# A two-layer graph network on one core: the order check and the tables of both edge stages made in pieces between the steps of the node projection

### Which function is being tuned?

```python
# x (6250, 512), src and dst (106250,) sorted by dst, edge_weight (106250,)
h = relu(layernorm(x))                                  # node projection:
xg = h @ W_gcn                                          #   (6250, 128)
msg = xg[src] * edge_weight[:, None]                    # first edge stage
x = x + (segment_sum(msg, dst) + b_gcn) @ W_fc.T + b_fc
h = relu(layernorm(x))
Q, K, V = h @ Wq, h @ Wk, h @ Wv                        # 8 heads of 64
score = exp(clip(einsum(K[src], Q[dst]) * scale, -5, 5))    # second edge stage
h_attn = segment_sum(V[src] * score, dst) / (segment_sum(score, dst) + 1e-6)
h = x + h_attn
out = x + batchnorm(h) * gamma + beta                   # over the nodes
```

### What does the change do?

The node projection now runs first, and its first 32 steps are unrolled (`peeled=8`). The order check, the tables of the first edge stage, the turned `W_fc` and the window tables are cut into pieces; each step of the projection on VectorE and on TensorE calls `tables(s)`, which does the piece of that step. Eight PSUM banks were used at once for the tables; now fifteen results pass in turn through banks 6 and 7, which the projection does not use, with two counting semaphores (`table_out`, `table_read`). The memset of `att` goes from VectorE to GpSimd. The load of `w_gcn` goes first, and the other loads are spread over the steps. The semaphores `vec_go`, `pe_go`, `sp_go`, `act_go` and `pool_go`, which are incremented and never waited for, become one, `go`.

```diff
@@ SyncE
+            sp.dma_start(w_gcn[:, :, :], W_gcn.rearrange("(k p) n -> p k n", p=P)).then_inc(gcn_in, 16)
+
+            def setup_loads(s):
+                if s == 0:
+                    sp.wait_ge(padded, 4)
+                    loads.append(load_chunks(sp, dst_raw, dst, E) + load_chunks(sp, next_raw, dst[1:E], E - 1)
+                                 + load_chunks(sp, src_raw, src, E) + load_chunks(sp, w_rows, edge_weight, E))
+                if s == 2:
...
+                if s in (4, 7, 10):
+                    i = (s - 4) // 3
+                    sp.dma_start(w_qkv[:, :, i * D:(i + 1) * D],
+                                 (Wq, Wk, Wv)[i].rearrange("(k p) n -> p k n", p=P)).then_inc(w_qkv_in, 16)
             def step0(turn, place):
+                if isinstance(turn, int):
+                    setup_loads(turn * RING + place)
@@ GpSimd, ahead of the wait for the stored rows
+            pool.wait_ge(windows_ready, 1)
+            nc.gpsimd.memset(att[:, 0:NW * HALF - 9 * NS], 0.0).then_inc(att_cleared, 1)
@@ VectorE
+            def read_table(j):
+                dve.wait_ge(table_out, j + 1)
+                return bank[:, 6 + j % 2, :]
+
+            def tables(s):
+                if s == 3:
+                    dve.wait_ge(edges_in, 16 * loads[0])
+                    nc.vector.tensor_tensor(falls, next_raw, dst_raw, ALU.is_lt).then_inc(order_counted, 1)
...
+                if s == 4:
+                    dve.wait_ge(order_summed, 1)
...
+                if s == 5:
+                    dve.wait_ge(edges_final, 1)
...
+                if s == 8:
+                    link(nc.vector.tensor_copy(chunk_of[:, 0:NS], read_table(0)[:, 0:NS]))
+                    dve.sem_inc(table_read, 1)
+                    for g in range(NG):
+                        last = nc.vector.tensor_scalar(first_selects[:, g, :], chunk_of[:, 0:NS], chunk_no[:, g:g + 1], None,
+                                                       ALU.is_equal)
+                    last.then_inc(selects_ready, 1)
...
+                if s in (11, 12):
+                    nc.vector.tensor_tensor(dst_in_block[:, :, s - 11], read_table(s - 10)[:, 0:NS], block_base[:, 0:NS],
+                                            ALU.subtract).then_inc(table_read, 1)
...
+                if s in (29, 30):
+                    low, high, reach = window_halves[s - 29]
+                    nc.vector.tensor_copy(rows_of[:, low:high], read_table(s - 16)[:, 0:high - low]).then_inc(table_read, 1)
+                if s == 30:
+                    dve.wait_ge(table_read, 15)
+                    dve.sem_inc(windows_ready, 1)
             def step0(turn, place):
                 node_stats(n0, turn, place)
+                if isinstance(turn, int):
+                    tables(turn * RING + place)
                 it = Item(turn, place, -4, NB)
...
-            run_steps(dve, NB, 0, 4, step0)
+            run_steps(dve, NB, 0, 4, step0, peeled=8)
-            nc.vector.memset(att[:, 0:NW * HALF - 9 * NS], 0.0).then_inc(windows_ready, 1)
@@ TensorE
+            def write_table(j):
+                if j >= 2:
+                    pe.wait_ge(table_read, j - 1)
+                return bank[:, 6 + j % 2, :]
+
+            def tables(s):
...
+                if s == 7:
+                    pe.wait_ge(later_ready, 1)
+                    to = write_table(0)
+                    for g in range(NG):
+                        last = nc.tensor.matmul(to[:, 0:NS], ones[:, :], first_later[:, g, :], start=(g == 0), stop=(g == NG - 1))
+                    last.then_inc(table_out, 1)
...
+                if 9 <= s < 15:
+                    rows, t = (dst_rows, src_rows, w_rows)[(s - 9) // 2], (s - 9) % 2
+                    to = write_table(s - 8)
+                    for g in range(NG):
+                        last = nc.tensor.matmul(to[:, 0:NS], rows[:, g, t * P:(t + 1) * P], first_selects[:, g, :],
+                                                start=(g == 0), stop=(g == NG - 1))
+                    last.then_inc(table_out, 1)
...
+                if 25 <= s < 29:
...
                     last.then_inc(n0.projected, 1)
+                if isinstance(turn, int):
+                    tables(turn * RING + place)
-            run_steps(pe, NB, 0, 2, step0)
+            run_steps(pe, NB, 0, 2, step0, peeled=8)
```

More of the change, by code:

```diff
@@ L319, in build_program @@
         edges_final = sem("edges_final")
+        gcn_in = sem("gcn_in")
         weights_in = sem("weights_in")
+        table_out = sem("table_out")
+        table_read = sem("table_read")
+        att_cleared = sem("att_cleared")
         padded = sem("padded")
@@ L547, in _ @@
         def _(sp):
[L549 to L558, removed]
+            sp.dma_start(w_gcn[:, :, :], W_gcn.rearrange("(k p) n -> p k n", p=P)).then_inc(gcn_in, 16)
[5 more added lines that the diff above has]
+                if s == 2:
+                    sp.dma_start(w_fc_rows, W_fc.rearrange("(k p) n -> p k n", p=P)).then_inc(weights_in, 16)
+                    sp.dma_start(b_gcn_col[:, :], b_gcn.rearrange("(p a) -> p a", a=1)).then_inc(weights_in, 16)
+                    sp.dma_start(bias_fc, b_fc.rearrange("(a n) -> a n", a=1).broadcast_to([P, D])).then_inc(weights_in, 16)
+                if s in (4, 7, 10):
+                    i = (s - 4) // 3
+                    sp.dma_start(w_qkv[:, :, i * D:(i + 1) * D],
+                                 (Wq, Wk, Wv)[i].rearrange("(k p) n -> p k n", p=P)).then_inc(w_qkv_in, 16)
             def step0(turn, place):
+                if isinstance(turn, int):
+                    setup_loads(turn * RING + place)
                 it = Item(turn, place, 3, NB)
@@ L586, in step1 @@
                     it.wait(sp, h1_ready)
-                    sp.sem_inc(sp_go, 1)
+                    sp.sem_inc(go, 1)
                     for w in range(2):
@@ L733, in gather0 @@
                 it.wait(pool, summed, back=LONG)
-                pool.sem_inc(pool_go, 1)
+                pool.sem_inc(go, 1)
                 for t in range(2):
@@ L827, in _ @@
             act.wait_ge(tables_ready, 1)
-            act.wait_ge(weights_in, 64)
+            act.wait_ge(weights_in, 48)
             def attention_rows(count):
                 act.wait_ge(kv_projected, count)
-                act.sem_inc(act_go, 1)
+                act.sem_inc(go, 1)
                 act.wait_ge(kv_free, count)
@@ L991, in _ @@
                 nc.vector.memset(tail_ones[half * WINDOW:half * WINDOW + WT, side], 1.0)
[L994 to L1009, removed]
+            block_row, same_row, ends_row = block_f[0:1, 0:NS], same_block[0:1, :], end_rows[0:1, 3, :]
@@ L1011, in last_dst @@
+            count_row, total_row, any_row = (end_rows[0:1, n, :] for n in range(3))
             def last_dst(t, n):
                 return dst_rows[:, :, t * P + P - 1:t * P + P].broadcast_to([P, NG, n])
[L1014 to L1047, removed]
-            link(nc.vector.scalar_tensor_tensor(ends_row, block_row, 1.0, ends_row, ALU.add, ALU.mult))
-            for i in range(1, GROUP):
-                n = len(range(i, NS, GROUP))
-                link(nc.vector.scalar_tensor_tensor(ends_row[:, i:NS:GROUP], ends_row[:, i:NS:GROUP], float(MODULUS ** i),
-                                                    ends_row[:, i - 1:i - 1 + (n - 1) * GROUP + 1:GROUP],
-                                                    ALU.mult, ALU.add))
@@ L1054, in _ @@
-            link(nc.vector.tensor_copy(finished[0:1, :], ends_row))
-            dve.wait_ge(tables_in_psum, 1)
-            for t in range(2):
-                nc.vector.tensor_tensor(dst_in_block[:, :, t], bank[:, 1 + t, 0:NS], block_base[:, 0:NS], ALU.subtract)
-                nc.vector.tensor_copy(first_rows[:, :, t], bank[:, 3 + t, 0:NS])
-                last = nc.vector.tensor_copy(weight_of[:, :, t], bank[:, 5 + t, 0:NS])
-            last.then_inc(tables_ready, 1)
-            dve.wait_ge(tables_ready, 1)
@@ L1094, in step0 @@
                     nc.vector.tensor_copy(xg_out[:, it.r, :], bank[:, 2 + it.r, 0:HID]).then_inc(n0.evacuated, 1)
-            run_steps(dve, NB, 0, 4, step0)
-            n = NW - 1
-            for t in range(2):
-                last = nc.vector.tensor_tensor(passed[:, t * NG:(t + 1) * NG, :], last_dst(t, n),
-                                               window_start.unsqueeze(1).broadcast_to([P, NG, n]), ALU.is_ge)
-            link(last)
-            link(nc.vector.tensor_reduce(blocks_passed, passed, AX.X, ALU.add))
@@ L1104, in _ @@
-            link(nc.vector.tensor_tensor(chunk_end, blocks_passed, tile_no, ALU.add))
-            for h, (low, high, reach) in enumerate(window_halves):
-                for j, g in enumerate(reach):
-                    for t in range(2):
-                        last = nc.vector.tensor_scalar(later[h][:, 2 * j + t, 0:high - low], slot_no[:, low:high],
-                                                       chunk_end[:, t * NG + g:t * NG + g + 1], None, ALU.is_gt)
```

(129 more changed lines are left out.)

150 lines of the change are left out of this document (119 added, 31 removed).

### What does the profiler show before the change?

The page is one execution under the profiler, slowest core; times in us unless marked ns, Lnnn a source line. Parts: engine busy times, 40 slices in busy tenths (PEclk is TensorE's granted clock), DMA queues, the critical chain, the costliest instruction groups (busy, mean ns, idle before and its releaser), DMA issues. The chain is left out here.

```text
span 3543.8 us, 71899 instructions
## 1 busy us (share of the span) xinstructions
PE 2723.6 (77%) x10748; PEld 1345.2 (38%) x10749; DVE 2476.8 (70%) x4728; ACT 1855.2 (52%) x7107; POOL 2334.5 (66%) x2872
## 2 busy tenths in 40 slices
PE   5757777777877778788888888888888888888650
PEld 3634444444444444333333333333333333333220
DVE  5664444454444444488888888888888888888989
ACT  2601212111211111388888888888888888888130
POOL 0147776677767677377777777777777777777435
PEclk9968898889888988999999999999999999999985
DMA  4413333334433334588888888888888888888528
GB/s 124 132 46 112 116 111 111 111 111 117 117 106 114 112 103 123 169 271 274 275 279 268 276 266 280 275 278 275 276 276 274 277 271 276 273 275 273 184 79 213
DMA packets 268026, 699.86 MB, mean 197 GB/s; under 512 B 41836, under 2 KB 88636, under 8 KB 267792
## 3 DMA queue, kind: packets, MB, share of 16 engines
q0 software_dynamic: 163328, 547.48, 49.0%
q1 hardware_dynamic: 104464, 150.31, 13.9%
HBM read 617.39 MB, written 80.24 MB: 197 GB/s over the span
## 5 line engine op out<-in xcount | busy, mean ns | idle before, releaser
L904 ACT ACTIVATE arena<-arena 128x64 f32<-128x64 f32 x5104 | 1269.1, 334 | 15.1
L736 POOL DMA_INDIRECT arena<-xg_rows,gather_rows x928 | 889.9, 959 | 528.7 <-issue 233.4
L748 POOL DMA_INDIRECT arena<-kv_rows,gather_rows x928 | 906.6, 977 | 499.7 <-issue 440.1
L1443 PE MATMUL bank<-arena 128*128 x1856 | 922.5, 620 | 310.6 <-DVE arena L1229 226.8
L1229 DVE TENSOR_TENSOR arena<-arena,bank 128x1024 f32<-128x1024 f32 x464 | 566.1, 1220 | 271.8 <-PE bank L1443 147.4
L1443 PEld LDWEIGHTS bank<-arena 128*128 128x128 f32 x1856 | 315.5, 189 | 743.3 <-issue 743.3
L1397 PE MATMUL bank<-arena 128*128 128x512 f32 x1176 | 549.3, 626 | 21.7 <-DVE arena L1175 14.5
L1242 DVE TENSOR_REDUCE arena<-arena 128x16 f32<-128x1024 f32 x464 | 561.5, 1210 | 0.0
L1182 DVE SCALAR_TENSOR_TENSOR arena<-arena,att,bank 128x128 f32<-128x128 f32 x464 | 159.4, 344 | 563.2 <-PE bank L1409 399.2
L1462 PE MATMUL bank<-arena 128*64 128x260 f32 x3712 | 517.8, 398 | 9.4 <-DVE att L1220 8.6
L1409 PE MATMUL bank<-arena 128*128 128x128 f32 x1856 | 344.4, 329 | 209.2 <-DVE arena L1182 150.5
(11 more groups left out here) (161 smaller groups left out, 1847.9 us busy)
## 6 DMA issues: line engine op xcount, KB each, us to landing
kv_rows<-arena SPq DMA_DIRECT2D x49, 512.0 KB
arena<-in_x_dram SPq DMA_DIRECT2D x96, 256.0 KB, 2.9
arena<-xg_rows,gather_rows POOLq DMA_INDIRECT x928
arena<-kv_rows,gather_rows POOLq DMA_INDIRECT x928
x_rows<-arena SPq DMA_DIRECT2D x98, 128.0 KB
h_rows<-arena SPq DMA_DIRECT2D x98, 128.0 KB
q_rows<-arena SPq DMA_DIRECT2D x49, 256.0 KB
arena<-q_rows SPq DMA_DIRECT2D x98, 128.0 KB
```

The lines of the kernel that those rows point to most:

```text
L736: pool.indirect_dma_start(out=xg_in[:, 2 * it.r + t, :], out_offset=None, in_=xg_dram, in_offset=bass.IndirectOffsetOnAxis(ap=gather_rows[ ...
L748: pool.indirect_dma_start(out=kv_in[:, it.r % RING, t, :], out_offset=None, in_=kv_dram, in_offset=bass.IndirectOffsetOnAxis(ap=gather_row ...
L904: last = nc.scalar.activation(message[:, it.r % RING, t, h, 0:DH], kv_in[:, it.r % RING, t, D + h * DH:D + (h + 1) * DH], ACT.Copy, scale= ...
L1443: last = nc.tensor.matmul(bank[:, 2 * (it.r % 2) + t, :], onehotT[:, it.r % 2, t, :], q_ring[:, bass.ds(windows[t] % QR * D, D)], start=Tr ...
```

### How long did it take before?

| | |
|---|---|
| time, median of 3 runs | 3554.66 us (3554.0 to 3554.68) |
| the profiled execution's own time | 3545.5 us |
| its span in the trace | 3543.8 us |
| PE (TensorE matmul) busy | 2723.6 us, 77% |
| DVE (VectorE) busy | 2476.8 us, 70% |
| POOL (GpSimd) busy | 2334.5 us, 66% |
| ACT (ScalarE) busy | 1855.2 us, 52% |

### Faster or slower?

About level: a run takes 0.29% more time than it did.

The changed kernel takes 3569.28 us (median of 20 executions, 3557.37 to 3582.58) against 3554.85 us for the kernel before (20 executions, 3543.98 to 3571.35): a ratio of 1.0029, 95% interval 1.0016 to 1.0042. By this ratio it is slower by about 10 us; the medians differ by 14.4. The profiled execution took 3569.71 us, its span is 3567.6 us.

What follows compares the result with a forecast made beforehand. GpSimd's nearly back-to-back gathers were taken to bound the edge loop: thirteenth slot 23 us sooner, raised to 27 for the loop's earlier chain, off the kernel before's 3554.85 us, giving 3528 us, range 3508 to 3542.

Steps and rivals of the forecast that it cites:

- The projection ends ten us later, at 169: Front of the kernel: start at 9, plus projection, tables and waits; last block out at about 169, ten us later.
- the waits: Front of the kernel: waits of the order check that stay exposed during the projection, put at 7 us.
- TensorE was taken as nearly full in the projection: Node projection: TensorE has little room, so table work adds to its 100 us, less a few us of gaps filled.
- the 55 forecast: TensorE's table matmuls at the front: 20.7 and 17.4 us for 88, an estimated 17 for 28 more, so 55 us.
- GpSimd's stop of 33.03 us: GpSimd's wait, after its gathers fill the ring's twelve slots, until the edge loop frees the first; claimed to go.
- its thirteenth slot starts 23 us sooner: GpSimd's gathers in the first edge stage: thirteenth slot starts at about 204 instead of 227.11, 23 us sooner.
- GpSimd's gathers set the pace: Edge loop: GpSimd issues gathers almost back to back, so their start decides the time; 23 us sooner.
- What counts is when the thirteenth slot starts: Edge loop: the earlier start of GpSimd's thirteenth slot, 23 us, was carried into the whole kernel's time.
- the 27 that were forecast: Total gain taken: 23 us from the thirteenth slot, a little more if the edge loop's earlier chain sets some blocks.
- The strongest way to the other side: Front: VectorE-TensorE round trips hold up the projection, which ends near 200, for 3566 us; slower had chance 0.04.

### Why was the prediction wrong?

The main cause of the measured outcome is not in what the change does at the front, which gains, but in where it leaves the code behind it. The unrolled projection puts 219 more instructions ahead of VectorE's loop over the slots of the first edge stage. In its new place two instruction fetches of 8192 bytes instead of one lie in the stand at the jump back, at each twelfth slot, and VectorE's next add comes 4.67 us after the one before it instead of 3.70. That costs about 25 us over the stage and turns a gain of some 15 us into a loss of 10. Both directions were measured. With 37 instructions that are never executed added to the changed kernel, so that the loop stands at its old place modulo 128 instructions, it took 3540.68 us, 0.9959 of the kernel before. With 91 such instructions added to the kernel before, so that its loop stands as in the changed kernel, that took 3580.08 us, 1.0080 of it. That the place of VectorE's code makes the loop slower or quicker is shown by these two runs; that the engine stands because it waits for the fetches is read from where they lie.

One part of the total stays open. With the one semaphore `go` split into five again, the changed kernel had the same slow loop (1169.7 us for 432 slots, where the changed kernel had 1170.9 and the kernel before 1146.5), and yet took 3558.58 us, 0.9999 of the kernel before and not 1.0029. Merging the five semaphores in the kernel before changed nothing (0.9994). So the 25 us are the loop's, but the net 10 us hold a remainder of like size that no run explains.

Point by point:

- *The projection ends ten us later, at 169.* Right in kind, off in size: 176.73 against 158.81, so 17.9. The term that was mis-sized is the waits. TensorE was taken as nearly full in the projection, with gaps that the tables would fill; in the kernel before it was busy 83.2 of the 100.4 us. The table matmuls took 49.7 us and not the 55 forecast (19.8 and 16.3 us for the 88 that the forecast started from, 20.7 and 17.4 before, and 9.4 and 4.2 for the other 28); the waits took more. VectorE waits 5.36 us for the fourth block of `x`, whose load now stands behind the edge loads, and 5.78 us for the first table. TensorE's gaps were not filled, they grew: it waits 40.7 us for ScalarE's rows, 12.2 of them ahead of the first block, where that was 19.4 us with 7.3 ahead of the first.
- *GpSimd's stop of 33.03 us goes, and its thirteenth slot starts 23 us sooner.* Right in kind; 17.3 us sooner, by the mis-sized waits above.
- *In the edge loop GpSimd's gathers set the pace.* Wrong. At 1.25 us each, the 864 gathers of 432 slots are 1080 us, and the loop took 1146.5 for them in the kernel before. From 300 to 1420 us the trace puts 96.1 us of GpSimd's idle time down to TensorE, which frees the slots (109.8 in the changed kernel), and none of TensorE's idle time to a gather. From slot 48 on VectorE adds a slot's sum a median of 26 us after the start of its gather (27 in the changed kernel), which is ten slots of the loop's 2.65 us: the ring is nearly full, and the chain of VectorE and TensorE sets the pace. VectorE's lead at slot 24 was 22.8 us, so this alone would have cost nothing.
- *What counts is when the thirteenth slot starts, so that what is won there is still there at the end.* This is the step that failed. It took the loop's time per slot as a constant of its instructions and put the new place of its code at nothing. The same instructions took 1170.9 us instead of 1146.5 for 432 slots, and 1147.0 once their place was put back. With the place put back the stage's last gather came 26.3 us sooner than in the kernel before, about the 27 that were forecast. The whole kernel then gained 11 us by the medians and 15 by the ratio; 4.5 of what is missing are the next effect, and the rest is not traced.
- *The strongest way to the other side, a projection that ends near 200.* Its time of 3566 us is close to the measured one by chance; the projection ended at 177.

A second, smaller effect came with the longer TensorE code. From the last gather of the first edge stage to the first of the second it is 48.8 us in the changed kernel and 44.6 before. Timeline of PE in that stretch, before and then after:

```profile
1434.22 2.59 PE L1409 MATMUL bank<-arena 128*128 128x128 f32 x16
1437.39 1.90 PE L1409 MATMUL bank<-arena 128*128 128x128 f32 x12 [0.58 <-DVE arena L1189]
```

```profile
1435.87 2.60 PE L1470 MATMUL bank<-arena 128*128 128x128 f32 x16
1441.94 2.92 PE L1470 MATMUL bank<-arena 128*128 128x128 f32 x12 [3.47 <-issue]
```

TensorE stands 3.47 us for nothing the profile names, and an instruction fetch of 16384 bytes starts in that gap, at 1439.5. With VectorE's code alone moved back the stand is still there (4.00 us), with the kernel before's TensorE code it is not, wherever VectorE's code stood (44.6 and 44.7 us between the two gathers). TensorE's code alone was not moved, so this one is read and not shown. It took back 4.5 of the 26 us by which the edge stage ended sooner with VectorE's code moved back (49.1 us against 44.6).

The Trainium skill says in "Runtime: NRT & Kernel Launch", section "Instruction fetch mechanics", that a taken branch whose target is not in the window of pages at hand "forces a DMA fetch of the target page before execution can continue". The trace agrees as far as it goes: at each jump a fetch starts 2.1 us (median) ahead of the first add in the kernel before. The page gives 16 KiB as the size of the blocks in which instructions are fetched; here the ones in step with VectorE's loop come as single packets of 8192 bytes, and the measurement decides.

### What carries over to other kernels?

A change that adds code ahead of a long loop moves that loop, so time the loop in both kernels, slot by slot, before crediting or blaming what the change does; here the move was worth 0.7% of the whole kernel, more than the change itself. Look for idle time put down to "issue" at the same place of every turn, and count the instruction fetches beside it; instructions in a branch that is not taken, 37 and 91 of them here, moved the code and changed nothing that is executed, so one such run shows whether the place is the cause. And before a gain at the start of a pipeline is carried to its end, look at how full its ring is and which side waits for the other: that side does not set the pace.

### What did the runs show of the hardware that was not expected?

- VectorE's loop over twelve slots (403 instructions in the program) is fetched anew in every turn: five packets of 8192 bytes in 32 or 33 of the 36 turns, in all the kernels traced, fast or slow. The Trainium skill's page "Perfetto Trace Analysis" says in "The 4-stage abstract model" that an instruction has 64 bytes; by that, an estimate, the 403 instructions are more than three such packets.
- The first add after a jump comes 2.1 us after a single fetch starts and 3.3 us after the first of two: 3.70 and 4.67 us from the add before it. Moving the code by 256 instructions in all gave the pattern of the kernel before, moving it by 91 that of a move by 219, which fits a period of 128 instructions; no other moves were run.
- Five engines that increment one semaphore cost the kernel before nothing that could be measured: 0.9994 (0.9980 to 1.0008). In the changed kernel five semaphores instead of one went with 0.9999 instead of 1.0029, which is not explained.
